# A prefetch mark on the closing branch of the loop over pairs of sequences

### What does this kernel compute?

```python
qkv = x @ w_attn + b_attn                       # q, k, v; 16 heads of 16 channels
a_self  = merge(softmax(causal(q @ k.T * inv)) @ v) @ w_oproj + b_oproj
a_cross = merge(softmax(q @ ck.T * inv + amask) @ cv) @ w_oproj + b_oproj
n = ln(x + 0.5 * (a_self + a_cross))
h = ln(n + gelu(n @ w_fc + b_fc) @ w_mproj + b_mproj)
X = h + softmax(h @ ctx.T / 16) @ ctx
out = relu(X @ W1.T + b1) @ W2.T + b2 + X
```

### What does the change do?

The loop was opened by `eng.Fori`; now it is opened by `nc.Fori` for the same single engine, with `hint_back_edge=True`. `run` is called once for each of the five engines, so every engine's loop gets it. Body, order, buffers, waits and number of trips stay.

```diff
             for i in range(-2, 2):
                 python_body(i)
-            with eng.Fori(0, (B - 4) // 2) as j:
+            with nc.Fori(0, (B - 4) // 2, engines=[eng.engine], hint_back_edge=True) as j:
                 for u in range(2):
 
                     body(None, lambda k, u=u: Seq(2 * j + (2 + u + k), j + (2 + u + k) // 2, (u + k) % 2))
```

### Where does the old version spend its time?

The page is one execution under the profiler, slowest core; times in us unless marked ns, Lnnn a source line. Parts: engine busy times, 40 slices in busy tenths (PEclk is TensorE's granted clock), DMA queues, the critical chain, the costliest instruction groups (busy, mean ns, idle before and its releaser), DMA issues.

```text
span 1651.2 us, 33924 instructions
## 1 busy us (share of the span) xinstructions
PE 1532.3 (93%) x11744; PEld 1172.4 (71%) x11776; DVE 957.8 (58%) x2027; ACT 723.2 (44%) x1537; POOL 510.3 (31%) x621
## 2 busy tenths in 40 slices
PE   4689999999999999999999999999999999999877
PEld 2467777777777777777777777777777777777655
DVE  5366655556665566665555666555566655666631
ACT  1233545544454544445454445455444445443441
POOL 1232233333233333223332322333332333332320
PEclk7799999999999999999999999999999999999997
DMA  3623443422444332344342234433234443323400
GB/s 94 166 58 70 92 92 67 87 65 57 90 91 84 74 79 62 68 91 91 73 85 71 64 74 91 91 67 88 65 56 91 91 83 75 79 60 62 84 8 7
DMA packets 70532, 125.61 MB, mean 76 GB/s; under 512 B 13192, under 2 KB 51176, under 8 KB 64104
## 3 DMA queue, kind: packets, MB, share of 16 engines
q1 hardware_dynamic: 70504, 125.24, 35.6%
HBM read 86.75 MB, written 37.35 MB: 75 GB/s over the span
## 4 chain that ended last, share of the span: by engine, by line
PE 76%; DVE 8%; issue 8%; ACT 4%; DMA 2%; POOL 1%; SPq 1%; DVEq 0%; ACTq 0%; POOLq 0%
PE gc_bank L559 13%; PE o_bank L427 9%; PE ga_bank L512 8%; PE gc_bank L547 7%; PE ga_bank L547 7%; PE gc_bank L531 4%; PE gc_bank L580 4%; PE ga_bank L492 4%; PE score_bank L410 3%; PE score_bank L402 3%; PE score_bank L467 2%; PE gc_bank L612 2%; PE gc_bank L570 2%; ACT qk_f L736 2%; PE gc_bank L524 2%
## 5 line engine op out<-in xcount | busy, mean ns | idle before, releaser
L899 DVE TENSOR_REDUCE mx<-score_bank 128x2 f32<-128x512 f32 (+3 forms) x576 | 348.9, 647 | 104.1 <-PE score_bank L467 63.1
L724 ACT ACTIVATE pf<-score_bank 128x512 f32<-128x512 f32 (+1 forms) x640 | 342.8, 595 | 76.4 <-PE score_bank L402 52.2
L559 PE MATMUL gc_bank<-wm,hid 128*128 128x256 f32 x1024 | 261.7, 389 | 0.0
L736 ACT ACTIVATE qk_f<-ga_bank,bqk 128x256 f32<-128x256 f32 (+1 forms) x192 | 71.0, 421 | 359.8 <-PE ga_bank L512 352.2
L1068 POOL TENSOR_TENSOR qk_r<-qk_f,qk_p 128x1178 f32<-128x1178 f32 x32 | 77.4, 2420 | 434.6 <-DVE qk_p L955 434.6
L559 PEld LDWEIGHTS gc_bank<-wm,hid 128*128 128x128 f32 x1024 | 182.3, 190 | 21.5
L427 PE MATMUL o_bank<-pf,vx 128*32 128x256 f32 (+2 forms) x3072 | 166.4, 349 | 0.3 <-POOL pf L1058 0.3
L857 DVE STREAM_TRANSPOSE tu<-o_bank 128x512 f32<-128x512 f32 x128 | 90.4, 706 | 122.1 <-PE o_bank L427 122.1
L1058 POOL TENSOR_SCALAR_AFFINE_SELECT pf<-pf 128x512 f32<-128x512 f32 x256 | 156.7, 636 | 0.0
L512 PE MATMUL ga_bank<-xTs,wqk 128*128 128x256 f32 x512 | 133.5, 396 | 9.7 <-DMA bqk<-in_b_qk 6.6
L547 PE MATMUL gc_bank<-nT,wfc 128*128 128x256 f32 x512 | 136.2, 400 | 6.6 <-ACT nT L757 5.0
(11 more groups left out here) (99 smaller groups left out, 2569.3 us busy)
## 6 DMA issues: line engine op xcount, KB each, us to landing
k_stack<-k_parts_scratch SPq DMA_DIRECT2D x192, 166.5 KB
k_parts_scratch<-qk_p SPq DMA_DIRECT2D x32, 499.5 KB, 4.1
q_parts_scratch<-qk_p SPq DMA_DIRECT2D x32, 384.0 KB, 2.6
q_stack<-q_parts_scratch SPq DMA_DIRECT2D x32, 384.0 KB
xTs<-in_x_chan SPq DMA_DIRECT2D x32, 256.0 KB, 2.7
q_stack<-q_parts_scratch SPq DMA_DIRECT2D x32, 256.0 KB
xt<-in_x_tok SPq DMA_DIRECT2D x32, 256.0 KB
out<-o_sb SPq DMA_DIRECT2D x32, 256.0 KB, 2.0
```

The lines of the kernel that those rows point to most:

```text
L559: mm = nc.tensor.matmul(gc[1][:, t * D:(t + 1) * D], hid[:, f, t * P:(t + 1) * P], wm[:, f, :], start=f == 0 and t == 0, stop=f == FC - 1, ...
L724: nc.scalar.activation(dst[0:rows, col:col + 512], score_bank(S_BANKS + m)[0:rows, :], ACT.Exp, scale=HD ** -0.5).then_inc(t_done, 1)
L736: nc.scalar.activation(qk_f[:, col:col + width], ga[:, g * width:(g + 1) * width], ACT.Identity, bias=bqk[:, which, g:g + 1]).then_inc(qk_ ...
L899: v.tensor_reduce(dst, src, AX_X, ALU.max, negate=True).then_inc(s_done, 1)
```

### How fast was the old version?

| what | value |
|---|---|
| median of 3 runs | 1652.42 us (1650.74 to 1653.45) |
| profiled execution, its own time | 1652.94 us |
| its span | 1651.2 us |
| mean granted TensorE clock | 0.973 of full speed |
| PE (TensorE) busy | 1532.3 us, 93% of the span, 11744 matmuls |
| PEld (its weight loads) busy | 1172.4 us, 71%, 11776 loads |
| DVE (VectorE) busy | 957.8 us, 58% |
| ACT (ScalarE) busy | 723.2 us, 44% |
| POOL (GpSimd) busy | 510.3 us, 31% |
| chain that ended last | PE 76%, DVE 8%, issue 8%, ACT 4%, DMA 2% |
| DMA packets of instruction queues | 28, 0.37 MB; none between 480 and 1500 us |

### What did the forecast say?

It took TensorE to bound the loop, its matmuls busy 46.94 and 46.77 us of a 48.60 us step. It summed 1652.42 - 0.4 (branches) + 0.6 (mark) to about 1652.6 us, 8 times in 10 between 1650.0 and 1655.5 us.

### What happened to the run time?

The edit hardly moved the run time (+0.26%).

| | before | with the mark |
|---|---|---|
| median (22 runs each) | 1652.37 us | 1656.37 us |
| lowest to highest | 1650.05 to 1654.17 us | 1650.71 to 1663.20 us |
| ratio | | 1.0026, 95% interval 1.0018 to 1.0034 |
| span of the profiled execution | 1651.2 us | 1655.8 us |

The account below looks back on a forecast made before the run.

Parts of the forecast that it names:

- the branch back costs next to nothing: At the loop's branch before step 10: TensorE's next load starts 0.03 us later, as before step 11 without a branch.
- 13 times a gap of 0.03 us at the branch: At TensorE's 13 taken branches: at most 13 x 0.03 = 0.4 us open to be saved, subtracted in the forecast.
- The price of the instruction: A few register or hint instructions per engine and trip: 0.6 us added, mostly hidden, about 0.2 us in all.
- The change touches only the branch that closes each second step, 13 times taken: At the loop's branch on each engine: all the change can give back is what those branches cost now.
- The argument from slack: In a loop step: engines other than TensorE have 19 us and more slack, so most of the addition vanishes.
- The slower rival that it named: Mark stalls TensorE's sequencer or misdirects prefetch at each branch: 13 x 0.4 = 5 us, 1658 us; slower by over 0.2%: 0.18.

### Why was the prediction wrong?

**What it had right.** It held that the branch back costs next to nothing, so that there is nothing to be saved. The 13 trips between TensorE's first and last branch took 1263.64 us without the mark and 1263.80 us with it, and neither kernel fetched any code in them. A trip has 1624 instructions on TensorE, 63 to 209 on the others. The Trainium skill, "Runtime: NRT & Kernel Launch", section "Instruction fetch mechanics", gives TensorE room for 2048 instructions and the others for 512, refilled in 16 KB blocks. By these sizes each body fits, and the trace agrees so far: there are no instruction packets from 238 to 1499 us. The size of the blocks agrees for TensorE alone: its packets here are of 16 KB, and those of the other engines of 8 KB. The same section warns that a taken branch out of a two-block window makes the engine fetch; TensorE's 1624 instructions, over six blocks of the 256 that it gives (an estimate from that figure), are reached again without a fetch, so here the measurement decides against it.

It nevertheless took 0.4 us, 13 times a gap of 0.03 us at the branch, off the time as saved in full, although it had read the same gap at a step boundary where no branch lies. Nothing was saved: with the mark the gap is still 0.03 us.

**The price of the instruction.** It put the added instructions at 0.6 us over all trips, 0.2 us when the saving is taken off. Measured: 0.16 us over 13 trips, in one profiled execution of each kernel. With the same instructions at the end of the body, ahead of the counter and the branch, the kernel took 1653.34 us beside 1652.52 us, a ratio of 1.0004 whose interval holds 1.

**The step that failed: it priced only the trips, and not the way out of the loop.** "The change touches only the branch that closes each second step, 13 times taken" left out the one time the branch is not taken. A mark that stands at the body's head changes what is fetched: the block of code behind the loop, which TensorE fetches at 231.7 us in the first trip without the mark, is not fetched while the loop runs, nor are two blocks of 8 KB of the other engines. The main cause of the 4 us is that the engines then wait for code behind the loop: TensorE 1.53 us just after the exit, ScalarE 4.37 us at its next relu (where it waited 2.29 us for TensorE before), VectorE 1.99 us at its row-max remainders. The last two reach TensorE through semaphores as 1.79 and 1.35 us. That makes 1.53 + 1.79 + 1.35 = 4.7 us of waits on TensorE, and the stretch behind the loop grows from 151.8 to 155.6 us, by 3.8 us. The two do not make a plain sum: TensorE's clock falls at other times behind the loop in the two executions, which adds to the delay right behind the exit and takes from it later. Instruction packets fit the waits: in each case the engine goes on 1.2 to 1.7 us after one has ended. The price is about 4 us once, where the prediction allowed 0.6 us for all that the mark adds.

**Why this is shown and not only argued.** The mark at the body's end, with the same instructions, brought back the fetches of the first trip, took away all three waits and returned the time of the kernel before (1653.34 us beside 1652.52 us). With the mark on TensorE alone only its packet was missing and only it waited (1.3 us); the kernel took 1654.69 us beside 1652.52 us, with a ratio of 1.0007 whose interval still holds 1. With the mark on all but TensorE only the other packets were missing, ScalarE and VectorE waited 4.6 and 2.1 us, and the kernel took 1656.13 us beside 1652.52 us, a ratio of 1.0020 (1.0009 to 1.0032). Why a mark at the head stops that fetch is not shown.

How the 4 us divide between the engines is not settled either. In the one profiled execution of each, the stretch behind the loop took 151.8 us before, 155.6 us with the mark on all engines, 152.5 us with it at the body's end, 155.8 us on TensorE alone and 157.2 us on all but TensorE. Parts of that are stretches at TensorE's lower clock: in the last three, one of 10.2 us some 85 us behind the exit, where the kernel before has 3.4 us and the changed one none.

**The argument from slack.** It held that the engines other than TensorE have 19 us of slack in a step, so that what they are given would vanish. An average slack does not cover a wait just ahead of a result that TensorE needs at once: with marks on these engines alone the kernel was slower by 0.20%, about 3.3 us, and TensorE waited 2.0 and 1.4 us for ScalarE's and VectorE's results.

**The slower rival that it named** was that the queue to the array runs dry at each branch, 5 us in 13 parts. That the sum came near the measured 4 us is chance: no branch in the loop cost anything, and TensorE stopped once at the exit and twice behind it for other engines.

**The wider spread** (12.5 us from lowest to highest, 4.1 us before) fits waits for code fetched from memory on demand, whose length may vary; the single waits were not compared over many executions, so this is not shown.

### What carries over to other kernels?

Ask first whether the loop's code is fetched again in each trip: instruction packets inside the loop, and "issue" waits at the head of its body. If there are none, a mark had nothing to give here, and at the body's head it can cost the fetch of the code behind the loop, about 4 us here. If there are, it may pay: with a body at a place where 9 blocks of 16 KB were fetched in each of its later trips, the same mark took the kernel from 1683.1 to 1660.6 us, and placing the loop's head at a block's start took it to 1653.4 us without any mark.

### What did the runs show that I had not expected?

- The same body of 1624 instructions, once more as a second loop, cost 5.2 us more in each later trip at one place in the code (102.4 against 97.2 us) and nothing at another. Of TensorE's memory for instructions this suggests that it also takes in the block behind the loop's end, and that at the bad place there is no room for that block beside the body; the mark, which stops that fetch, stops the refetching too. Both fit one mechanism, but the memory itself was not seen.
- A wait for code can cost more than its length. Shortly after the 1.53 us at the exit TensorE's granted clock was at its lower level (1.2 GHz) for 3.4 us, and 10 us behind the exit its matmuls were 2.5 us late. The same fall followed the wait of 1.3 us with the mark on TensorE alone. It is not there in the kernel before, nor with the mark at the body's end or on all engines but TensorE, where TensorE does not wait. But with two loops and marks in both, a wait of 1.72 us at the first exit was not followed by it. The windows, changed kernel:

```profile
1505.70:1509.10 3.40, 3.31 (x9) 2.36 (x10) 2.55 (x5) 0.00 (x0) 0.00 (x0) 0.51 0.45 144
```

and the kernel with the mark at the body's end, about the same place in the program (in the same time 15 matmuls in place of 9):

```profile
1503.90:1507.30 3.40, 3.01 (x15) 2.46 (x16) 3.05 (x6) 0.00 (x0) 0.00 (x0) 1.00 0.42 127
```

- ScalarE and VectorE did not wait at their exits but some 48 and 70 us behind them, presumably where the code that they had ran out; and with two marked loops the second exit brought no wait of over 1 us for code. How far behind the exit a block's end lies seems to decide the price. What exactly makes an engine begin to fetch again after the exit stays open.
